# Expert weight loads in smaller pieces, the router one unit earlier and a reordered drain, in a fused attention and expert kernel

### What is the reference?

```python
def _L0_attn_ref(x_q, w_qkv, b_qkv, w_out, b_out):      # 12 heads of 16, C = 192
    qkv = einsum('bne,fe->bnf', x_q, w_qkv) + b_qkv
    ...
    attn = softmax(einsum('bhqd,bhkd->bhqk', q * SCALING, k) + 1.0, axis=-1)
    out = einsum('bhqk,bhkd->bhqd', attn, v)
    ...
    return einsum('bne,fe->bnf', out, w_out) + b_out

def _L0_ffn_ref(x, ...):                                # 8 experts, top 2, C = 192, H = 768
    logits = x @ router_w.T + base_bias + gain_bias + align_bias + 0.1 * energy - 0.1 * fatigue
    g, idx = top_k(logits, 2)
    gates_full = ... softmax(g) scattered to the two experts of each token ...
    def body(acc, p):                                   # for each expert
        W1 = wf1 + mg1 * ws1 + hf1
        h = square(maximum(flat_x @ W1 + bb1, 0.0))
        W2 = wf2 + mg2 * ws2 + hf2
        y = h @ W2 + bb2
        return (acc + ge[:, None] * y, None)
    ...

h = concatenate([patch embedding of x with its class token, txt], axis=1)   # 16 x (1 + 49 + 128) tokens
h = h + _L0_attn_ref(_layernorm(h), ...)
h = h + _L0_ffn_ref(_layernorm(h), ...)
```

### Which lines change?

The weights' schedule becomes a table by step: the accumulation of `h_fast` and the load of `w_slow` are cut into their up part (two transfers) and their down part (one transfer), which stand in steps of their own, and the loads of `w_fast` move to the end of other steps. The last expert's combination on VectorE moves behind the tile table. The tile `kdiag` has the head of a pair ahead of the pair, so that the piece that one transfer writes to a partition is one run of three pairs instead of three runs. The router's transposes, matmuls, copies and norms move one unit forward, and so does the output projection. In the drain GpSimd's and VectorE's work is put in another order, the list ends are filled from two queues, and TensorE gets extra matmuls that write nothing that is used (`keep_warm`) at several places.

```diff
-        kdiag = [sb(f"kdiag{i}", [98, PAIRS, 2, T], F32R) for i in range(NBUF)]
+        kdiag = [sb(f"kdiag{i}", [98, 2, PAIRS, T], F32R) for i in range(NBUF)]
...
-        WARM_FILL, WARM_DRAIN = 22, 14
+        EARLY = B + 2
+        WARM_FILL, WARM_ROWS, WARM_OUT, WARM_RANK, WARM_TABLE, WARM_LOAD = 22, {B + 2: 8, B + 3: 20}, 6, 30, 44, 8
         QK_DMAS = 9
...
-        def weight_turn(s, off):
-
-            e, r = divmod(s - off, 3)
-            return e if r == 0 and 0 < e < E else None
-
-        FAST, HEBB, UP, DOWN = -5, -3, -1, 0
+        FAST_AT = {0: 1, 2: 2, 4: 3, 7: 4, 10: 5, 13: 6, 15: 7}
+        HEBB_UP_AT = {1: 1, 3: 2, 5: 3, 8: 4, 11: 5, 14: 6, 16: 7}
+        HEBB_DOWN_AT = {2: 1, 4: 2, 6: 3, 9: 4, 12: 5, 15: 6, 17: 7}
+        SLOW_UP_AT = {1: 1, 3: 2, 6: 3, 9: 4, 12: 5, 15: 6, 18: 7}
+        SLOW_DOWN_AT = {2: 1, 4: 2, 7: 3, 10: 4, 13: 5, 15: 6, 18: 7}
+        UP_AT = {0: 0, 2: 1, 5: 2, 8: 3, 11: 4, 14: 5, 16: 6}
+        DOWN_AT = {1: 0, 3: 1, 6: 2, 9: 3, 12: 4, 15: 5, 17: 6}
...
-                            sp.dma_start(k[32 * g + 16 * a:32 * g + 16 * a + 16, :, a, :].rearrange(
-                                "x (w c) t -> x w c t", w=2).bitcast(F32),
-                                tile[64 + 32 * a:96 + 32 * a].bitcast(F32)).then_inc(done, 16)
+                            sp.dma_start(k[32 * g + 16 * a:32 * g + 16 * a + 16, a].rearrange(
+                                "x (w c) t -> x w (c t)", w=2).bitcast(F32),
+                                tile[64 + 32 * a:96 + 32 * a].rearrange("x c t -> x (c t)").bitcast(F32)).then_inc(done, 16)
...
+                if s == 0:
                     sp.wait_ge(a_pre, PRE_STAGE)
                     sp.wait_ge(t_pre, PRE_T)
                     sp.wait_ge(v_pre, PRE_V)
                     sp.wait_ge(g_pre, PRE_G)
-                    load_fast(1)
-                e = weight_turn(s, FAST)
-                if on(e) and e > 1:
-                    sp.wait_ge(hebb_in, 48 * (e - 1))
-                    load_fast(e)
-                e = weight_turn(s, HEBB)
+                e = SLOW_UP_AT.get(s)
                 if on(e):
                     sp.wait_ge(up_prep, e)
                     load_slow(e, slice(0, 2), slow_up_in)
+                e = SLOW_DOWN_AT.get(s)
+                if on(e):
                     sp.wait_ge(down_prep, e)
                     load_slow(e, slice(2, 3), slow_down_in)
+                e = FAST_AT.get(s)
+                if on(e):
+                    if e > 1:
+                        sp.wait_ge(hebb_down_in[(e - 2) % 2], 16 * turns(e - 2, 2))
+                        sp.wait_ge(hebb_up_in[(e - 2) % 2], 32 * turns(e - 2, 2))
+                    load_fast(e)
 
             run_steps(step)
 
             sp.wait_ge(tab_ok, 1)
-            for e in range(E):
+            for e in range(E // 2):
                 row = sp.value_load(tabi[0:1, 2 * BLOCKS + e:2 * BLOCKS + e + 1], min_val=0, max_val=E * CAP)
                 sp.dma_start(slots_dram[bass.ds(row, 128), :], empty[:]).then_inc(pad_done, 16)
...
-                    mm(pS[u % 2][0:HT, 0:2 * T], qpack[g % NBUF][0:96, p, a * HT:(a + 1) * HT], kdiag[g % NBUF][0:96, p, :, :],
+                    mm(pS[u % 2][0:HT, 0:2 * T], qpack[g % NBUF][0:96, p, a * HT:(a + 1) * HT], kdiag[g % NBUF][0:96, :, p, :],
...
+                    if u == 3 and on(r0):
+                        keep_warm(WARM_ROWS.get(s, 0))
                         pe.wait_ge(xn2_ok, n(r0))
                         if s >= 7:
                             pe.wait_ge(rank_ok, (s - 1) // 2 - 2)
                         transpose_rows(pV, xn2[:, r0 % 4]).then_inc(x2T_ps, 1)
...
-                    if u == 6 and on(r0):
+                    if u == 5 and on(r0):
...
-                    if u == 8 and on(r1):
+                    if u == 7 and on(r1):
+                        if s == EARLY:
+                            ranks(k)
+                            keep_warm(WARM_OUT)
+                            pe.wait_ge(rank_ok, k)
...
-                    if s > B and 4 <= u < 10:
+                    if s in (B + 1, B + 2) and 4 <= u < 10:
                         keep_warm(1)
...
+                    if u == 10 and on(k) and s != EARLY:
+                        if s == LAST - 1:
+                            keep_warm(WARM_RANK)
+                        ranks(k)
...
-            pe.wait_ge(rank_ok, B // 2)
             pe.wait_ge(cum_ok, 4 * (B // 2))
-            pe.wait_ge(h2_ok, B)
-            mm(pV[:, 0:E], kon[0:HT, K_ONE:K_ONE + 128], cum[:, 4, :], start=True, stop=True).then_inc(cnt_ps, 1)
+            mm(pX[:, 0:E], kon[0:HT, K_ONE:K_ONE + 128], cum[:, 4, :], start=True, stop=True).then_inc(cnt_ps, 1)
...
+            keep_warm(WARM_TABLE, pT[0])
             pe.wait_ge(tab_ok, 1)
-
+            pe.wait_ge(rank_ok, B // 2)
+            pe.wait_ge(h2_ok, B)
             pe.wait_ge(sc_done, 16 * TOPK * 2 * B)
-            keep_warm(WARM_DRAIN)
+            keep_warm(WARM_LOAD, pT[0])
...
-                    if u == 5 and on(r0):
+                    if u == 4 and on(r0):
...
+                    if u == 6 and on(r0):
+                        act.wait_ge(rt_ps, n(r0))
+                        if r0 >= 2:
+                            act.wait_ge(lin_ok, r0 // 2)
+                        sl = slice(2 * (r0 % 2), 2 * (r0 % 2) + 2)
+                        sc.copy(rt[:, sl, :], p_route().rearrange("p (a r) -> p a r", a=2)).then_inc(rt_cp, 1)
...
+            for e in range(E // 2, E):
+                row = act.value_load(tabi[0:1, 2 * BLOCKS + e:2 * BLOCKS + e + 1], min_val=0, max_val=E * CAP)
+                sc.dma_start(slots_dram[bass.ds(row, 128), :], empty[:]).then_inc(pad_done, 16)
...
+            def combine_up_wait(e):
+
+                dve.wait_ge(hebb_up_in[e % 2], 32 * turns(e, 2))
+                dve.wait_ge(slow_up_in, 32 * e + 32)
+                if e == 0:
+                    dve.wait_ge(s_sm, 16 * small_loads)
+
+            def combine_down(e):
+
+                dve.wait_ge(hebb_down_in[e % 2], 16 * turns(e, 2))
+                dve.wait_ge(slow_down_in, 16 * e + 16)
+                expert_part(2, e)
...
+                    if u == 7 and s == EARLY:
+                        for i in range(3):
+                            gate(i)
+                        rows_of_pair()
...
+                    e = UP_AT.get(s)
+                    if on(e):
                         if u == 9:
...
+                            combine_up_wait(e)
+                        if u in (9, 10):
+                            expert_part(u - 9, e)
+                    e = DOWN_AT.get(s)
+                    if on(e) and u == (9 if s < B else 4):
+                        combine_down(e)
+                if on(k) and s != EARLY:
+                    rows_of_pair()
...
+            combine_up_wait(E - 1)
+            expert_part(0, E - 1)
+            expert_part(1, E - 1)
+            combine_down(E - 1)
...
-            def load_hebb(e):
-                if e:
-                    pool.wait_ge(up_prep, e)
+            def hebb_up(e):
+
+                if e > 1:
+                    pool.wait_ge(up_prep, e - 1)
                 pool.wait_ge(fast_in[e % 2], 48 * turns(e, 2))
                 settle(pool)
-                for dst, src in expert_loads(expert(e), h_fast1, h_fast2, e):
-                    pool.dma_start(dst, src, accum_op=ALU.add).then_inc(hebb_in, 16)
+                for dst, src in expert_loads(expert(e), h_fast1, h_fast2, e)[0:2]:
+                    pool.dma_start(dst, src, accum_op=ALU.add).then_inc(hebb_up_in[e % 2], 16)
+
+            def hebb_down(e):
+
+                if e > 1:
+                    pool.wait_ge(down_prep, e - 1)
+                settle(pool)
+                for dst, src in expert_loads(expert(e), h_fast1, h_fast2, e)[2:3]:
+                    pool.dma_start(dst, src, accum_op=ALU.add).then_inc(hebb_down_in[e % 2], 16)
...
+                if s <= B:
+                    if on(kp):
+                        scatters(0, 5)
+                    if on(k):
+                        count_before()
+                    if on(r0):
+                        probe_norms(r0)
+                    hebb()
+                    if on(k):
+                        slot_tokens()
+                    if on(r1):
+                        rsqrt2(r1)
+                    if on(p2):
+                        rsqrt1()
+                    if on(kp):
+                        scatters(5, 8)
+                    if on(k):
+                        slot_gates()
+                elif s == B + 1:
+                    scatters(0, 5)
+                    probe_norms(r0)
+                    scatters(5, 8)
+                    rsqrt2(r1)
+                    hebb()
+                elif s == B + 2:
+                    count_before()
+                    probe_norms(r0)
+                    slot_tokens()
+                    slot_gates()
+                elif s == B + 3:
+                    scatters(0, 4)
```

(154 more changed lines are left out.)

55 lines of the change are left out of this document (3 added, 52 removed).

### What does the profiler show before the change?

One profiled execution on the slowest core, in us unless ns is written; L12 is line 12 of the kernel. 1 busy time (PEld: TensorE's weight loads), 2 busy tenths in 40 slices (PEclk: granted clock), 3 DMA queues, 4 the chain that ended last, 5 costly groups with the idle time before them and its releaser, 6 DMA issues. The chain is left out here.

```text
span 736.0 us, 15380 instructions
## 1 busy us (share of the span) xinstructions
PE 597.2 (81%) x4518; PEld 502.6 (68%) x4519; DVE 408.4 (55%) x1174; ACT 304.1 (41%) x959; POOL 282.0 (38%) x390
## 2 busy tenths in 40 slices
PE   0840579969979996999999845389999999999991
PEld 0740466757657774777776645389999999999991
DVE  0452345845755885576887455235555555555551
ACT  1300114633533664444565421045555555555550
POOL 5031300220452375264556476313333333333332
PEclk9985577995976999667999975699999999999997
DMA  9664772483563557555637553313222222222221
GB/s 263 217 157 118 136 159 69 116 179 84 84 160 92 125 146 140 146 94 141 169 91 160 141 99 88 89 33 45 43 43 43 43 43 43 43 43 43 43 23 16
DMA packets 81802, 73.74 MB, mean 100 GB/s; under 512 B 16858, under 2 KB 73778, under 8 KB 81698
## 3 DMA queue, kind: packets, MB, share of 16 engines
q1 hardware_dynamic: 54840, 52.66, 27.3%
q0 software_dynamic: 25536, 19.66, 18.3%
q10 hardware_dynamic: 1376, 0.82, 0.6%
HBM read 45.42 MB, written 16.55 MB: 84 GB/s over the span
## 5 line engine op out<-in xcount | busy, mean ns | idle before, releaser
L1454 POOL DMA_INDIRECT out_rows<-work,gate_row x52 | 90.3, 1737 | 168.7 <-DVE work L1296 83.0
L850 ACT ACTIVATE probs<-pT 89x356 f32<-89x356 f32 x192 | 88.6, 464 | 151.3 <-PE pT L588 151.2
L1129 DVE TENSOR_REDUCE mx<-pS 89x2 f32<-89x356 f32 x192 | 96.1, 520 | 73.3 <-PE pS L574 71.8
L753 PE MATMUL pV<-experts,vboth 128*128 x624 | 111.2, 327 | 0.9 <-DVE work L1291 0.9
L574 PE MATMUL pS<-kdiag,qpack 96*89 96x356 f32 x192 | 78.4, 412 | 36.4 <-DMA kdiag<-qk_lo 27.1
L753 PEld LDWEIGHTS pV<-experts,vboth 128*128 128x128 f32 x624 | 100.4, 190 | 2.2 <-issue 1.5
L1283 DVE TENSOR_TENSOR vboth<-stage_s 128x384 f32<-128x384 f32 x104 | 58.1, 559 | 56.3 <-ACT stage_s L940 56.3
L1373 POOL DMA_INDIRECT slots<-slot_rows,rowi x64 | 63.3, 990 | 27.8 <-issue 25.9
L588 PE MATMUL pT<-qpack,kdiag 98*89 98x178 f32 x384 | 72.1, 281 | 1.1 <-DMA qpack<-mT 0.4
L930 ACT COPY xn2T<-pX 128x128 f32<-128x128 f32 x52 | 13.9, 267 | 134.4 <-PE pX L727 134.4
L574 PEld LDWEIGHTS pS<-kdiag,qpack 96*89 96x89 f32 x192 | 36.6, 193 | 46.5 <-DMA kdiag<-qk_lo 28.7
(11 more groups left out here) (243 smaller groups left out, 1283.7 us busy)
## 6 DMA issues: line engine op xcount, KB each, us to landing
xs<-slots SPq DMA_DIRECT2D x52, 97.0 KB, 1.9
experts<-in_L_ffn_w_fast SPq DMA_DIRECT2D x8, 576.0 KB
stage_s<-in_L_ffn_w_slow SPq DMA_DIRECT2D x8, 576.0 KB, 11.2
experts<-in_L_ffn_h_fast POOLq DMA_DIRECT2D x8, 576.0 KB, 20.3
qpack<-qk_hi SPq DMA_DIRECT2D x32, 133.5 KB, 3.1
kdiag<-qk_hi SPq DMA_DIRECT2D x64, 66.8 KB, 3.0
experts<-in_L_ffn_w_fast SPq DMA_DIRECT2D x8, 384.0 KB
stage_s<-in_L_ffn_w_slow SPq DMA_DIRECT2D x8, 384.0 KB
```

The source lines that it names most:

```text
L753: last = mm(pV[:, 0:C], hid[par][:, k * 128:(k + 1) * 128], experts[:, bass.ds(ew, 1), c0:c0 + C].rearrange("p a w -> p (a w)"), start=(k ...
L850: sc.activation(probs[:, u % UR].rearrange("p h t -> p (h t)"), pT[u % 2][0:HT, 0:2 * T], ACT.Exp).then_inc(ex_ok[u % UR], 1)
L1129: v.tensor_reduce(mx[:, :, pp, a], pS[u % 2][0:HT, 0:2 * T].rearrange("p (h t) -> p h t", h=2), AX.X, ALU.max).then_inc(mx_ok[u % UR], 1)
L1454: g.indirect_dma_start(out, bass.IndirectOffsetOnAxis(ap=gate_row[r][:, 1:2].bitcast(U32), axis=0), ygate[r % 2], None, compute_op=ALU.add ...
```

### How long did it take before?

| | us |
|---|---|
| median of 3 runs | 754.45 (746.29 to 756.41) |
| profiled execution, its own time | 737.77 |
| its span | 736.0 |
| PE busy | 597.2 (81%) |
| VectorE busy | 408.4 (55%) |
| ScalarE busy | 304.1 (41%) |
| GpSimd busy | 282.0 (38%) |

### Did it help?

The kernel now needs 3.9% more time.

The changed kernel took 781.53 us in the median of 4 runs (771.12 to 789.68), the kernel before 750.37 us (738.66 to 756.41); the ratio is 1.039 with a 95% interval of 1.022 to 1.056. Every ratio here compares only the faster state of executions of each kernel, so it need not be the quotient of the medians given beside it.

The account below looks back on a forecast made before the run. The prediction took the steps to be bound by TensorE at a clock that falls away. It summed 754.5 - 30 (steps) - 4 (list-end fill) - 6 (drain reordering and extra matmuls) = 714 us, range 690 to 748 us.

Parts of the forecast that it names:

- the first term: Steps: spreading weights over more steps and writing kdiag in longer runs ends fewer waits late; 30 of 72 us lost.
- a wait costs more by the low clock behind it than by its own length: Steps: five kdiag waits total only 27.1 us; the stretch at half clock following such a wait costs more.
- the waits may only change places: Steps: caveat that waits may move rather than vanish, making the range wide upward; no separate size given.
- The drain: Drain: filling list ends from two queues saves some 4 us; reordering and extra matmuls save about 6 us more.
- left the chain as said: Drain: with the list ends' fill on two queues, the scatters would end last; some 4 us saved.
- The way named for the other side: Steps: early router brings xn waits, small queue waits delay kdiag, clock falls more often; about 772 us; slower had chance 0.10.

### Why was the prediction wrong?

The prediction gave 714 us, from 30 us fewer in the steps and 10 us fewer in the drain, counted down from 754.5 us; 781.5 us were measured against 750.4 us, 4% slower.

**The main cause** is a new wait at the start of the steps. The change moves the output projection ahead of the transpose of the row maxima, so the small transfer that carries these maxima into `qpack` is issued behind the projection's twelve matmuls instead of at their start; and it cuts the Hebbian accumulation into pieces that GpSimd issues in most steps within 4 us of that transfer. Where a step had no accumulation, the transfer's last packet was done 2.4 us after its issue and PE did not wait; where it had one, that took 2.7 to 7.4 us, and PE waited up to 5.2 us, in twelve steps of thirteen and 25.2 us in all, against 0.4 us before (5.3 us of them in first steps that have no projection yet). Neither part makes most of the loss alone: with the projection put back the changed kernel took 754.1 us, with the weights' old schedule put back 751.5 us, with both 745.6 us, so that by these medians 21.5 us (18.6 us by the shortest executions) come only from the two together. With the projection back the transfers were still slow, 3.1 to 5.6 us, but had 4.4 to 6.8 us before they were needed. That of the weights' transfers it is the accumulations is read from the trace; the run with the weights' old schedule moved all of them back.

The Trainium skill's page "DMA: Bandwidth & Descriptors", section "Queues, rings and completion order", says that a DMA engine takes turns between the queues that have work for it. The trace agrees in so far as a transfer on SyncE's queue took 7.4 us from issue to its last packet with GpSimd's accumulation in flight and 2.4 us without; whose packets went first is not shown here.

**Why 25 us of waiting cost more than 25 us.** In all, TensorE was hardly more idle than before: from 90 us to the last values 37.4 us instead of 32.6 us, since the waits for kdiag went as those for the maxima came. But these came at the start of twelve steps, and eleven of those steps ran at a mean granted clock of 0.58 to 0.66, where the four steps without such a wait had 0.91 to 1.00. Within the wait of 5.22 us the clock went from 1.00 to 0.50 (2.4 to 1.2 GHz), and it was still 0.50 at 216 to 220 us, some twelve to sixteen microseconds behind it. In all it was 0.50 for 231 us instead of 106 us, and from 90 to 420 us the same 330 us held 1,896 matmuls instead of 2,210. The time at 0.50 fell with the loss: 169 us with the projection put back, 150 us with the weights' old schedule, 142 us with both, at 32.0, 34.9 and 32.2 us of idle time. The Trainium skill's page "TensorE: Matmul & The Clock Gate", Part 1, says that an idle TensorE drops to half its clock and that activity releases it; the trace agrees on the fall within the wait, and shows the release late, with the clock at 0.50 while TensorE was busy for all of 216 to 220 us and at 1.00 only from 222.3 us.

**The step that failed** is the first term: that spreading the weights over more steps and writing kdiag in longer runs takes waits away, worth 30 us. It did take away the waits it was meant for: those for kdiag fell from 27.1 to 5.9 us. That was the schedule's doing and not the longer runs': with the weights' old schedule and the new layout of kdiag they were back at 22.4 us. Its view that a wait costs more by the low clock behind it than by its own length was right, and so was its warning that the waits may only change places; they did, from kdiag to the maxima, and to more steps, so that instead of 30 us fewer the time at half clock grew from 106 to 231 us. The prediction counted only the transfer that was late before. In four steps of the kernel before the maxima had been just as slow, 5.2 to 6.3 us, hidden behind a wait for kdiag. And it did not ask what else each new piece of accumulation would meet in its step, nor what the projection, moved one unit, would be placed in front of. The second could be read from the code: in unit 8 of TensorE's step the transpose of the maxima stood directly ahead of the projection.

**The drain** came out right in total: 10 us were predicted, and the way from the last values to the first slot transpose fell from 54.2 to 45.4 us. The fill of the list ends left the chain as said, and the scatters' landing ended it instead. How much of this is the drain's own new order is open: with only the router and the projection one unit earlier, and the old drain, the same way took 48.1 us. With the projection and the weights both put back, the changed kernel is 5 us faster than the kernel before by the medians (745.6 against 750.8 us), a ratio of 0.990 (0.981 to 0.999).

**The way named for the other side**, the router one unit earlier and many small pieces of weights making waits for xn and kdiag, came near in time, 772 us, and was partly right in its cause: it did blame a unit moved too early and the pieces. But it looked for the waits at xn and kdiag, and they came at the row maxima; that its time came so near was luck.

**What stays open.** With the projection put back, the spread weights still cost 8.5 us over the old schedule. In that run PE waited 10.6 us for VectorE's maxima and 9.7 us for ScalarE's exponentials, and VectorE does the experts' combination one unit later than before, next to the end of the step; that this is the cause was not tried. Nor were the accumulations moved back by themselves, nor kdiag's new layout and the router's own units timed alone.

### What carries over to other kernels?

When work is moved forward in a software pipeline, look at what it is put in front of: the twelve matmuls were moved by one unit, and the harm was to a 0.25 us transpose that fed the next step through a transfer. Spreading a bulk transfer over more steps lowers each burst but raises the number of steps that meet one; list the small transfers that a next step waits for, their issue and their first use, and keep bulk pieces away from that stretch or give it more slack. A wait that seems to cost nothing may only be hidden behind another one: before that one is removed, look at what would have ended next. And test such a change as a square of its parts: here the parts cost 6 to 9 us each alone and 36 us together.

### What was not expected of the hardware?

A step can run at half clock behind a very short wait, and the wait need not be what brought the clock down. In the changed kernel PE waited 0.93 us, from 229.2 to 230.1 us. The step behind it had a mean granted clock of 0.60 (the granted clock is the third column from the end), but the clock was at 0.50 already when this wait had barely begun; in the microseconds ahead of it PE had been busy for 1.67 of 2.00 us and 0.87 of 1.00 us. What brought the fall is not shown. Nor did every short wait go with one: behind the first, of 1.22 us, the step's mean was 0.93.

```profile
226.00:228.00 2.00, 1.67 (x19) 1.00 (x16) 1.92 (x6) 1.69 (x7) 1.85 (x3) 1.00 1.20 170
228.00:229.00 1.00, 0.87 (x9) 0.30 (x5) 0.85 (x6) 0.41 (x2) 0.78 (x4) 1.00 1.28 207
229.20:230.10 0.90, 0.00 (x0) 0.00 (x1) 0.53 (x1) 0.00 (x0) 0.82 (x2) 0.50 1.02 322
```

And moving bulk work away from a collision can cost nearly as much as the collision: with the accumulation at the start of GpSimd's step the waits for qpack fell from 25.2 to 9.0 us, but waits of 11.7 and 11.1 us for other results (0.9 and 1.3 us in the changed kernel) took their place, and the kernel took 773.1 us.
